# A graph network on one core: a new order of sort, sums and additions in the stage that does them together

### What is the reference?

```python
row, col = edge_index[0], edge_index[1]
attn = softmax_by_row(q[row] . k[col] / sqrt(HD) + edge_bias, cut)   # 8 heads
out = segment_sum(attn[:, :, None] * v[col], row, num_segments=n)    # summed here
out = out.reshape(n, 128) @ Wo.T + bo
return layer_norm(x + out) * ln_g + ln_b
# later layers: gather and segment_sum by destination, on edges sorted by dst
```

### Which lines change?

TensorE does the sort of a slot first and all its sums after it; ScalarE copies the turned one-hots first and squares after. VectorE reads the accumulator's columns into registers at the slot's start, scales the first message ahead of the additions, and alternates the seven additions with the seven rank operations; in a slot with two ticks the second message and its additions come after the comparison. The wait at the end of placing moves to where the next writer needs it.

```diff
@@ PE
                 for n in range(-1, n_slots):
-                    ticks = sum_ticks[n]
-                    if ticks:
-                        sum_tick(ticks[0])
                     if n + 1 < R:
                         spread_keys(n + 1)
                         turn_low(n + 1)
-                    for t in ticks[1:]:
-                        sum_tick(t)
                     if 0 <= n < R:
                         look_up(n)
                     if n + 1 < R:
                         tables(n + 1)
+                    for t in sum_ticks[n]:
+                        sum_tick(t)
@@ ACT
                 for n in range(-1, n_slots):
-                    ticks = sum_ticks[n]
-                    for t in ticks[:1]:
-                        if t + 1 < R:
-                            one_hot(t + 1)
                     if n + 1 < R:
                         low_back(n + 1)
-                    for t in ticks[1:]:
+                    for t in sum_ticks[n]:
                         if t + 1 < R:
                             one_hot(t + 1)
@@ DVE
                 def place(g):
                     dve.wait_ge(looked, g + 1)
+                    if g:
+                        dve.wait_ge(at_ready, g)
...
                     dve.tensor_tensor(group(at_i, g), at[:], rank[:, g % 3], ALU.add).then_inc(at_ready, 1)
-                    dve.wait_ge(at_ready, g + 1)
-
-                def ranks(g):
-                    dve.wait_ge(keys_spread, g + 1)
-                    if g:
-                        dve.wait_ge(ranked, G * g)
-                    for j in range(G):
-                        t = g * G + j
-                        dve.scalar_tensor_tensor(same[:, j, :], ps_key[:, j, :], pay[:, t, 0:1], c.before[:],
-                                                 ALU.is_equal, ALU.mult,
-                                                 accum_out=rank[:, g % 3, j:j + 1]).then_inc(ranked, 1)
+
+                def rank_tile(g, j):
+                    if j == 0:
+                        dve.wait_ge(keys_spread, g + 1)
+                        if g >= 3:
+                            dve.wait_ge(at_ready, g - 2)
+                        if g:
+                            dve.wait_ge(ranked, G * g)
+                    dve.scalar_tensor_tensor(same[:, j, :], ps_key[:, j, :], pay[:, g * G + j, 0:1], c.before[:],
+                                             ALU.is_equal, ALU.mult,
+                                             accum_out=rank[:, g % 3, j:j + 1]).then_inc(ranked, 1)
...
-                def additions(w):
+                def first_columns(w):
                     _, base = nc.values_load_multi_w_load_instructions(
                         o0.base[0:1, w * 8:w * 8 + 8], engines=[dve.engine], min_val=0, max_val=N,
                         skip_runtime_bounds_check_because="keys are node numbers")
-                    dve.wait_ge(summed, w + 1)
-                    for j in range(G):
-                        dve.wait_ge(added, 1 + w * G + j)
-                        to = acc[:, bass.ds(base[j], P)]
-                        dve.tensor_tensor(to, to, ps_sum[:, j, :], ALU.add).then_inc(added, 1)
-
-                def sum_tick(t):
-                    if 0 <= t - 1 < R:
-                        additions(t - 1)
-                    if t + 1 < R:
-                        message(t + 1)
+                    return base
+
+                def add(w, j, base):
+                    if j == 0:
+                        dve.wait_ge(summed, w + 1)
+                    dve.wait_ge(added, 1 + w * G + j)
+                    to = acc[:, bass.ds(base[j], P)]
+                    dve.tensor_tensor(to, to, ps_sum[:, j, :], ALU.add).then_inc(added, 1)
...
                 for n in range(-1, n_slots):
                     ticks = sum_ticks[n]
+                    w = ticks[0] - 1 if ticks and 0 <= ticks[0] - 1 < R else None
+                    base = first_columns(w) if w is not None else None
                     if 0 <= n < R:
                         add_tables(n)
                     if 0 <= n - 1 < R:
                         place(n - 1)
-                    for t in ticks[:1]:
-                        sum_tick(t)
+                    if ticks and ticks[0] + 1 < R:
+                        message(ticks[0] + 1)
+                    for j in range(G):
+                        if n + 1 < R:
+                            rank_tile(n + 1, j)
+                        if w is not None:
+                            add(w, j, base)
                     if 2 <= n + 2 < R:
                         compare(n + 2)
                     for t in ticks[1:]:
-                        sum_tick(t)
-                    if n + 1 < R:
-                        ranks(n + 1)
+                        if t + 1 < R:
+                            message(t + 1)
+                        if 0 <= t - 1 < R:
+                            base = first_columns(t - 1)
+                            for j in range(G):
+                                add(t - 1, j, base)
```

### What did one profiled run look like?

How to read it: one execution, slowest core, us unless ns; L and a number is a source line. 1 busy time by engine, 2 the same in 40 slices (tenths; PEclk the granted TensorE clock), 3 DMA queues, 4 the chain that set the end, 5 groups by cost and what they waited for, 6 DMA issues and landing times. The chain is left out here.

```text
span 9891.9 us, 126524 instructions
## 1 busy us (share of the span) xinstructions
PE 5812.9 (59%) x33682; PEld 5019.6 (51%) x33682; DVE 5293.0 (54%) x14739; ACT 1940.4 (20%) x3223; POOL 6078.0 (61%) x6199
## 2 busy tenths in 40 slices
PE   6777747777356666674677764577762333433334
PEld 5666637777344444453566663566652333333333
DVE  7666634444755555575477773344454444444445
ACT  0111111111122222210244442344430000000000
POOL 2777727777344444454677761777735777667774
PEclk8555568888656666655899995555555555655556
DMA  0000027777211111101555542343311111121111
GB/s 8 2 2 2 2 83 211 209 209 209 79 43 41 41 41 41 39 11 30 145 137 135 137 108 34 77 79 79 79 33 49 52 52 52 50 56 52 52 52 47
DMA packets 843234, 707.71 MB, mean 72 GB/s; under 512 B 308546, under 2 KB 734276, under 8 KB 842490
## 3 DMA queue, kind: packets, MB, share of 16 engines
q0 software_dynamic: 211680, 354.89, 14.7%
q1 hardware_dynamic: 500604, 287.21, 11.9%
q10 hardware_dynamic: 130584, 61.48, 2.2%
HBM read 608.58 MB, written 94.38 MB: 71 GB/s over the span
## 5 line engine op out<-in xcount | busy, mean ns | idle before, releaser
L1636 PE MATMUL sum_ps_sum<-sum_hot,sum_msg 128*128 128x128 f32 x3528 | 841.9, 431 | 1437.2 <-DVE acc L1605 1367.9
L1636 PEld LDWEIGHTS sum_ps_sum<-sum_hot,sum_msg 128*128 128x128 f32 x3528 | 771.0, 330 | 1508.4 <-DVE acc L1605 1431.5
L568 POOL DMA_INDIRECT payload_dst<-place_dst_pay,place_dst_at_i x882 | 913.1, 1035 | 961.7 <-DVE place_dst_at_i L756 703.4
L1704 POOL DMA_INDIRECT attend_rows<-h_table,dst_other x882 | 872.6, 989 | 515.5 <-issue 267.2
L1580 POOL DMA_INDIRECT sum_rows<-x_table,dst_other x882 | 847.3, 961 | 485.2 <-issue 268.6
L440 POOL DMA_INDIRECT payload_src<-load_src_pay_slot,load_src_at_i x882 | 864.2, 980 | 437.7 <-issue 275.6
L1704 POOL DMA_INDIRECT attend_rows<-xl_table,dst_other x882 | 875.6, 993 | 393.2 <-issue 268.7
L1281 POOL DMA_INDIRECT scores_rows<-kv_table,scores_idx x882 | 836.5, 948 | 421.0 <-issue 248.9
L1580 POOL DMA_INDIRECT sum_rows<-conv_table,dst_other x882 | 846.5, 960 | 349.6 <-issue 268.6
L1776 PE MATMUL attend_ps_sum<-attend_hot,attend_msg 128*128 128x128 f32 x3528 | 670.5, 365 | 499.7 <-DVE acc L1937 499.7
L1776 PEld LDWEIGHTS attend_ps_sum<-attend_hot,attend_msg 128*128 128x128 f32 x3528 | 617.2, 270 | 543.6 <-issue 471.9
(11 more groups left out here) (466 smaller groups left out, 13758.4 us busy)
## 6 DMA issues: line engine op xcount, KB each, us to landing
attend_win<-xr_table SPq DMA_DIRECT2D x882, 68.0 KB
scores_win<-q_table ACTq DMA_DIRECT2D x882, 64.0 KB
spill<-scores_rows SPq DMA_DIRECT2D x126, 448.0 KB
place_dst_rows<-spill SPq DMA_DIRECT2D x126, 448.0 KB
attend_rel_all<-rel_flat_dst SPq DMA_DIRECT2D x252, 224.0 KB
payload_src<-load_src_pay_slot,load_src_at_i POOLq DMA_INDIRECT x882
scores_rows<-kv_table,scores_idx POOLq DMA_INDIRECT x882
payload_dst<-place_dst_pay,place_dst_at_i POOLq DMA_INDIRECT x882
```

The lines of the kernel that those rows point to most:

```text
L568: pool.indirect_dma_start(o.payload, bass.IndirectOffsetOnAxis(ap=at_i[:, t:t + 1].bitcast(U32), axis=0), pay[:, t, :], None).then_inc(sca ...
L1636: mm = pe.matmul(ps_sum[:, n, j, :], msg[:, n, j, :], hot[:, n, j, :], start=True, stop=True)
L1704: pool.indirect_dma_start(rows[:, g % RING, j, :], None, table, bass.IndirectOffsetOnAxis(ap=o.other[:, t:t + 1].bitcast(U32), axis=0)).th ...
```

### What were the times without the change?

| | |
|---|---|
| median of 3 runs | 9892.19 us (9885.96 to 9899.58) |
| the profiled execution's own time | 9893.61 us |
| its span in the profile | 9891.9 us |
| busy share of the span: PE, DVE, ACT, POOL | 59%, 54%, 20%, 61% |
| joined stage, first to last scatter | 2786.1 to 4615.9 us |
| granted clock of PE in 3200 to 3600 us, as a share of full speed | 0.62 |

### Faster or slower?

The edit saved 3.4% of the run time.

| | us |
|---|---|
| before, median of 4 runs | 9889.08 (9883.65 to 9899.58) |
| changed, median of 4 runs | 9557.22 (9544.99 to 9564.79) |
| ratio | 0.9662, 95% interval 0.9645 to 0.9679 |
| the changed kernel's profiled execution, its own time and its span | 9544.99 and 9543.3 |

The change takes 332 us off the median. The time was saved where the change was made. The length of each slot can be read from the starts of the table additions in the timeline of VectorE; slots 4 to 97, which carry the sums (61 slots with one, 33 with two), took 1497.6 us before and 1153.6 us after. The 27 slots from 98 to 124 went from 281.6 to 287.1 us.

A forecast was written before the change was run, and what follows sets the result against it. The prediction took a ring of waits between TensorE and VectorE to bound the slots with sums, no engine being full. Savings of 62 x 4.0 + 33 x 2.1 = 317 us took 9892 to 9575 us, range 9470 to 9690.

The forecast's parts named there:

- the slot was a ring through TensorE and VectorE: Joined stage, 95 slots with sums: additions, sums, sort on TensorE, table additions and placing on VectorE, additions again; no engine full.
- the 8.6 us that VectorE was said to work: Slot with one sum before the change: table additions 13.95 us apart, less VectorE's idle 2.21, 2.28 and about 0.85 us.
- A slot with one sum goes from 13.95 to 9.9 us: Joined stage, 62 slots with one sum: VectorE places, scales and compares while TensorE sums, 4.0 us less each.
- A slot with two sums goes from 19.8 to 17.7 us: Joined stage, 33 slots with two sums: about 8 us more than a single slot, 2.1 us less than before.
- In all 317 us less: Whole kernel: 62 x 4.0 + 33 x 2.1 us saved, with slots of the norms hardly changed.
- a ring of sums, key spreading, and ranks alternating with additions: New slot with one sum: sums 3.26 us, key spreading, additions at most 2.81 plus seven ranks at 0.35, about 9 us.
- VectorE's own work about as long: New slot with one sum: VectorE works 8.6 us and perhaps 0.85 us of register reads, about the remaining ring's length.
- TensorE's work is 8.7 us: Slot with one sum before the change: TensorE runs almost without a break from 3510.63 to 3519.34, then waits 5.24 us.
- The strongest way to slower: Single slots stay at 13.95 us, second message adds about 2 us to 33 double slots: 9958 us; slower 0.05.

### Why was the prediction right?

The main cause of the measured outcome is TensorE's order. With the sort put ahead of the sums on TensorE and ScalarE, and VectorE left as it was, the kernel took 9576.84 us where the kernel before, run beside it, took 9891.01 us: 314 us of the 332 us that the whole change brought. In the slots with sums the whole change took TensorE's waits for the accumulator additions from 519.7 to 82.1 us.

Point by point:

- *No engine was full; the slot was a ring through TensorE and VectorE, and the new order cuts it.* Right. The 94 slots in which groups are summed went from 1498 to 1154 us while TensorE's idle time in them went from 520 to 105 us. Only the 8.6 us that VectorE was said to work in a slot with one sum are too many: they hold the pauses between additions that wait for each other, and its busy time in that slot is 7.76 us.
- *A slot with one sum goes from 13.95 to 9.9 us, 4.0 less.* The size was a little low: such slots took 14.02 us on average before and 9.41 after, 4.6 less.
- *A slot with two sums goes from 19.8 to 17.7 us, since the second message and the second additions still stand between the two sums.* Right: 19.46 to 17.57 us, and in the timeline the second sums start 7.4 us after the first, behind a message of 1.09 and additions of 2.80 us.
- *In all 317 us less.* 332 us by the medians. In the profiled executions 61 slots with one sum gave 282 us and 33 with two gave 62 us; the slots after the sums took 5.5 us more.
- *What is left is a ring of sums, key spreading, and ranks alternating with additions, about 9 us, with VectorE's own work about as long.* This step failed, and that its sum came out near is in part luck: TensorE's own work, read at 8.7 us but not taken for what sets the new slot, happens to be about as long. VectorE is busy for 67% of the new stretch (768.54 of 1154 us), TensorE for 91%. In a slot with one sum TensorE goes from sums to sums in 9.0 us without a wait; all its waits for additions stand in slots with two sums. The message, left out of that ring, does hold VectorE up for 270.3 us; with a third message buffer that fell to 0.5 us, but VectorE then waited elsewhere and the kernel took 9577.97 us, no less than with two buffers. Alternating isn't needed either: with the additions first and the ranks after them the kernel took 9578.52 us, 21 us more, and the two intervals overlap. What sets a slot with one sum now is TensorE's own work, without a gap.
- *TensorE's work is 8.7 us.* It isn't one number. Slots with one sum in the changed kernel, from one table addition to the next, took between 7.0 and 11.0 us, and the same look-up took 1.72 us at a granted clock (a share of full speed) of 0.92 and 3.17 us at 0.50. With the waits gone TensorE was busy 71 us longer in the stretch for the same instructions, mostly in the look-ups, which went from 162.8 to 235.3 us: the removed waits were worth 415 us, the longer work took 71 of it back.

That the clock sets the rest was tested by giving TensorE more to do. Issuing seven transposes of each slot twice raised the granted clock in the stretch from 0.61 to 0.73 and took the kernel from 9557.22 to 9502.22 us. The same doubling took the kernel with TensorE's and ScalarE's new order alone from 9576.84 to 9513.44 us (clock 0.55 to 0.71) and the kernel with three message buffers from 9577.97 to 9465.15 us (0.55 to 0.75). TensorE's idle time did not fall in any of the three (105 to 109, 73 to 99 and 71 to 77 us); its busy time did, by 58, 101 and 140 us. So the third buffer was worth 37 us once the clock was high, and nothing while it was low. The clock can't be set by itself in a kernel, so that these slots follow it rests on three pairs that agree and on instructions that are shorter at the higher clock, 1.83 us at 1.00 against 3.32 us at 0.50 for the same sums.

The Trainium skill, "TensorE: Matmul & The Clock Gate", section "Part 1: The HAM clock gate (the "warmup" mystery)", has two levels, 1.2 GHz as the default and 2.4 GHz once activity has released the gate. The trace agrees on the two levels: 0.50 and 1.00 are the granted clocks of whole stretches, and 3.32 against 1.83 us is nearly a factor of two.

The strongest way to slower, that alternation and new waits would eat the overlap, didn't come about. A new wait of 270.3 us did appear, but on VectorE and mostly in time that it had to spare: its waits of all kinds in the stretch went from 574 to 353 us. In the slots with two sums it does hold up the second sums: without it TensorE's waits for additions fell from 82.1 to 46.8 us.

### What carries over to other kernels?

When two engines hand work to each other within a slot and both stand idle, look at the order on the engine that issues in sequence: what the other engine needs at the start of its next slot should come before what waits for that engine now. Add up the new slot for each engine, and take the longest as the estimate, with TensorE's work as a range over both levels of its clock: here 71 of the 415 us of removed waits came back as longer work of the same instructions. Once TensorE has hardly a gap left, taking away another engine's waits may bring nothing; read the granted clock beside the busy time before the next change.

### What did the hardware show that was not expected?

- More work on TensorE made the kernel faster: some 660 transposes more in the stretch of the sums took its busy time from 1049 to 990 us, the clock from 0.61 to 0.73, and the kernel from 9557.22 to 9502.22 us.
- Taking waits from TensorE did not raise its mean clock: it was busy for 65% of the stretch at 0.62 (before), for 91% at 0.61 (the change) and for 94% at 0.55 (its and ScalarE's order changed alone). The means count the waits too, and in the kernel before the clock was 0.50 in a wait, 3519.40 to 3524.50 us. In the changed kernel TensorE worked without a break from 3411.3 to 3421.8 us, all of it at 0.50. Why the doubled transposes raise the clock is open.
- Not all work follows the clock: with the transposes issued twice, the seven matmuls that tally a group's tables took 2.36 us at a clock of 1.00 (from 3499.98 us) and 2.37 us at 0.50 (from 3517.39 us), while the look-ups ahead of them took 1.72 and 3.17 us. Why is open.
- Seven additions that each wait for the one before them took 2.81 us in the kernel before, and its seven ranks 2.0 us; alternated, the fourteen took 3.3 us (3426.71 to 3430.00 us), since the ranks fill the pauses between the additions. With the additions put first again, VectorE's busy time in the stretch rose by 46 us and its idle time before additions by 75 us. It was worth little here, since VectorE had room.
